# A macaron layer stack on one core: the second attention's front reordered, the shared expert's products interleaved, and added transposes ahead of five stretches

## What was changed

In the second attention, TensorE projects the first four parts, turns the second batch, projects the values of the first batch and the fifth part, and runs the last three projections behind row scores 3, 7 and 11; VectorE and ScalarE follow with their splitting in a new order. ScalarE and GpSimd write the constant rows of slots 2 and 3 ahead of the splitting. SyncE clears the slots' tails in eight pieces, one in each of the first eight units, instead of all at the front, and loads unit 3 ahead of the store of the third half. In the shared expert, `second_half` is divided: the gated tile is turned, then comes the next tile's first product, then the second product. SyncE loads the first four experts ahead of the last two y stores. `keep_busy`, transposes of the identity matrix, is added at five places: both expert stages (one line, two passes), the two attentions and behind the second feed-forward's first half.

```diff
--- before.py
+++ after.py
@@ -155,6 +155,7 @@
         R1 = [W13[:, 6144 + 512 * r:6656 + 512 * r] for r in range(2)]
         SCRATCH = 21
         PIECES = 7
+        LATE = 6
 
         PT = [[W13[:, 1024 * (3 * b + c):1024 * (3 * b + c + 1)].bitcast(BF16).rearrange("p (x t) -> p x t", x=4)
                for c in range(3)] for b in range(B)]
@@ -327,6 +328,12 @@
             def parts_stored(n, b, h):
                 sp.wait_ge(S[f"sp_stored{b}{h}"], STORED * (n + 1))
 
+            def store_tiles(n, lo, hi):
+
+                for t in range(lo, hi):
+                    sp.wait_ge(S["s_y"], n * T + t + 1)
+                    sp.dma_start(y_dram[n][0][t * P:(t + 1) * P, :], X[:, t, :]).then_inc(S["y_stored"], 16)
+
             def experts(n):
                 def load(e, k, first=False):
 
@@ -347,16 +354,11 @@
                     sp.wait_ge(S[f"g_scatter{r}"], (n + 1) * 4 * TOPK * 16)
                 for k in range(NB):
                     load(k, k, True)
+                store_tiles(n, LATE, T)
                 load_weights(ROUTE // SI, NE * C, "w13_tail")
                 with sp.Fori(1, NE // NB) as h:
                     for k in range(NB):
                         load(NB * h + k, k)
-
-            def store_tiles(n):
-
-                for t in range(T):
-                    sp.wait_ge(S["s_y"], n * T + t + 1)
-                    sp.dma_start(y_dram[n][0][t * P:(t + 1) * P, :], X[:, t, :]).then_inc(S["y_stored"], 16)
 
             def load_sum(n):
                 for k, dst in enumerate((X, XN)):
@@ -395,12 +397,14 @@
                 sp.wait_ge(S[f"wo_psum{b}"], 2)
             sp.dma_start(SW13, d["sw13"]).then_inc(S["sw13_in"], 16)
             sp.dma_start(WA[:, :, :], d["wa1"]).then_inc(S["attn1_in"], 16)
-            store_tiles(0)
+            store_tiles(0, 0, LATE)
             experts(0)
             load_sum(0)
 
-            for s in range(2):
-                sp.dma_start(slots[:, :, s, D:], bc(empty[:, s, D:], [P, NE, ROW - D], 1)).then_inc(S["init_rows"], 16)
+            def clear_slots(lo, hi):
+
+                for s in range(2):
+                    sp.dma_start(slots[:, lo:hi, s, D:], bc(empty[:, s, D:], [P, hi - lo, ROW - D], 1)).then_inc(S["init_rows"], 16)
 
             def max_rows(u, slot):
 
@@ -417,8 +421,8 @@
             load_unit(1)
             load_unit(2)
             max_rows(0, 0)
+            load_unit(3)
             store_half(1, 1, 0)
-            load_unit(3)
             max_rows(1, 1)
             store_half(1, 1, 1)
             for b in range(B):
@@ -430,6 +434,8 @@
                 sp.wait_ge(S["u1_scores"], 16 * u + 16)
                 load_unit(u + 4)
                 max_rows(u + 2, (u + 2) % 4)
+                if u < 8:
+                    clear_slots(4 * u, 4 * u + 4)
                 if u < PIECES:
                     load_weights(u * SCRATCH // PIECES, (u + 1) * SCRATCH // PIECES, "w13_in")
             max_rows(14, 2)
@@ -437,7 +443,7 @@
 
             sp.wait_ge(S["u1_va"], UNITS)
             sp.dma_start(SW13, d["sw13"]).then_inc(S["sw13_in"], 16)
-            store_tiles(1)
+            store_tiles(1, 0, LATE)
             experts(1)
             load_sum(1)
             rows = out.rearrange("b n d -> (b n) d")
@@ -462,6 +468,12 @@
                         last = nc.tensor.transpose(PS[:, q if bank is None else bank, o:o + P],
                                                    XN[:, 2 * q + h, c * P:(c + 1) * P], ident[:, :])
                 last.then_inc(S[f"xt_psum{b}"], 1)
+
+            def keep_busy(n, bank):
+
+
+                for _ in range(n):
+                    nc.tensor.transpose(PS[:, bank, 0:P], ident[:, :], ident[:, :])
 
             def ln_pair(n, b, i, bank=None):
                 transpose_pair(LN_TURN[n], b, i, S[f"xn_ready{b}"], TB * n + 2 * i + 2, bank)
@@ -571,6 +583,7 @@
                 ff_base(0)
                 ff_turn_gates(1, 0)
                 ff_add(1, 0)
+                keep_busy(14, 1)
                 ln_transposes(3, 0)
                 pe.wait_ge(S["shared_in"], 32)
                 route_logits(0, 0)
@@ -639,6 +652,7 @@
                         pe.wait_ge(S["a0_full"], T)
                         pe.wait_ge(S["a0_rope"], T)
                         pe.wait_ge(S["a0_v"], T)
+                        keep_busy(14, 4)
                     if pair >= 3:
 
                         pe.wait_ge(S["u0_square"], pair - 2)
@@ -728,7 +742,7 @@
                 last.then_inc(S["s_h"], 1)
 
             def shared(n):
-                def second_half(t):
+                def turn_gated(t):
                     q = n * T + t
                     pe.wait_ge(S["s_g"], q + 1)
                     if t >= 1:
@@ -737,6 +751,9 @@
                         w = min(P, SI - k * P)
                         last = nc.tensor.transpose(PS[0:w, 4, k * P:(k + 1) * P], GSH[t % 2][:, k * P:k * P + w], ident[:, :])
                     last.then_inc(S["s_gt_psum"], 1)
+
+                def second_half(t):
+                    q = n * T + t
                     pe.wait_ge(S["s_gt"], q + 1)
                     if t >= 1:
                         pe.wait_ge(S["s_y"], q)
@@ -751,9 +768,10 @@
                     positions(0, 1)
                 pe.wait_ge(S["g_weight0"], n + 1)
                 for t in range(T):
-                    second_half(t)
+                    turn_gated(t)
                     if t + 2 < T:
                         first_half(n, t + 2)
+                    second_half(t)
 
             def experts(n):
                 def turn_x(e, k, h, fresh=False):
@@ -814,6 +832,9 @@
                         down(e - 1, before, h if k else h - 1, first and k == 1)
                 pe.wait_ge(S["w13_in"], 96 + 48 * PIECES * n)
                 pe.wait_ge(S["s_y"], T * (n + 1))
+                for r in range(2):
+                    pe.wait_ge(S[f"g_scatter{r}"], (n + 1) * 4 * TOPK * 16)
+                keep_busy(12, 3)
                 turn_x(0, 0, 0, True)
                 for k in range(NB):
                     step(k, k, 0, first=True)
@@ -825,12 +846,14 @@
                 down(NE - 1, NB - 1, NE // NB - 1, False)
 
             def attn1():
+                pe.wait_ge(S["y_sum"], 1)
+                keep_busy(16, 4)
                 ln_transposes(4, 0)
                 pe.wait_ge(S["attn1_in"], 16)
-                for r in range(8):
+
+                def project(r):
+
                     b, half, x = r // 4, r // 2 % 2, r % 2
-                    if r == 4:
-                        ln_transposes(4, 1)
                     xt_wait(LN_TURN[4], b, 1)
                     if r >= 2:
                         pe.wait_ge(S["sp_rest"], T + r - 1)
@@ -955,17 +978,23 @@
                             post_first(u, j, m)
 
                 for r in range(4):
+                    project(r)
+                ln_transposes(4, 1)
+                for t in range(TB):
+                    project_v(t)
+                project(4)
+                for r in range(4):
                     xt_wait(LN_TURN[4], r // 2, r % 2)
                 pe.wait_ge(S["stack_pad01"], 1)
                 for z in range(AHEAD):
                     row_scores(z)
-                    if 8 <= z < 16 and z % 2:
-                        project_v((z - 9) // 2)
-                    if z == 19:
+                    if z in (3, 7, 11):
+                        project(5 + z // 4)
+                    elif z == 19:
                         pe.wait_ge(S["sp_rest"], T + 8)
                         turn_maxima(0)
-                    if z >= 20 and z % 2 == 0:
-                        project_v(4 + (z - 20) // 2)
+                    elif z >= 20 and z % 2 == 0:
+                        project_v(TB + (z - 20) // 2)
                 pe.wait_ge(S["a1_v"], T)
                 pe.wait_ge(S["stack_pad23"], 1)
                 for u in range(UNITS):
@@ -1351,8 +1380,11 @@
                     moments(4, b)
                     norm(4, b)
 
-                for r in range(8):
+                def rest1(r):
                     rest(T + r, r % 2, PS[:, 6 + r % 2:7 + r % 2, :], PT[r // 4][0][:, qk_part(r), :], 1)
+
+                for r in range(5):
+                    rest1(r)
 
                 def maximum(z):
                     w, x = z // 16, z % 16
@@ -1458,6 +1490,8 @@
 
                 for z in range(AHEAD):
                     maximum(z)
+                    if z in (6, 10, 16):
+                        rest1(5 + (z - 6) // 4)
                 for u in range(UNITS):
                     unit(u)
                 dve.wait_ge(S["u1_diff"], UNITS - 1)
@@ -1709,29 +1743,22 @@
                     last = act_fn(KS[r][96:128, :, :].rearrange("p m t -> p (m t)"), one[96:128, 0:1].broadcast_to([32, MU * N]),
                                   ACT.Copy)
                 last.then_inc(S["stack_pad01"], 1)
-                deviation(4, 0)
-                evacuate_xt(LN_TURN[4], 0)
-                deviation(4, 1)
-
-                def mid_part(r):
```

(45 more changed lines are left out.)

## The program it belongs to

```python
x = x + 0.5 * lora_ffn(layernorm(x))                      # top 2 of 8
x = x + polynomial_attention(x)
x = x + 0.5 * lora_ffn(layernorm(x))
x = x + 0.5 * moe(layernorm(x))                           # the first shared and routed experts, n = 0
x = x + differential_attention(layernorm(x))              # the second attention, attn1
x = x + 0.5 * moe(layernorm(x))                           # n = 1

# moe: a shared expert, and 32 routed ones of capacity 256, top 6
shared = silu(xf @ sw1) * (xf @ sw3) @ sw2
h  = silu(einsum('ecd,edi->eci', xb, w1)) * einsum('ecd,edi->eci', xb, w3)
ob = einsum('eci,eid->ecd', h, w2)

# differential_attention: 16 heads, two maps of width 8 each
p1 = softmax(einsum('bthd,bshd->bhts', q1, k1) * scaling)
p2 = softmax(einsum('bthd,bshd->bhts', q2, k2) * scaling)
attn = p1 @ v - lambda_full * (p2 @ v)
attn = attn * rsqrt(mean(attn * attn) + EPS) * subln_weight * (1 - LAMBDA_INIT)
return attn.reshape(B, T, 256) @ Wo.T
```

## The kernel as it stood

| | |
|---|---|
| median of 3 runs (lowest to highest) | 952.25 us (951.28 to 952.51) |
| profiled execution, its own time / span | 956.09 us / 954.2 us |
| TensorE matmul busy | 787.8 us, 83% |
| VectorE, ScalarE, GpSimd busy | 523.4, 417.6, 405.4 us |
| mean granted TensorE clock | 0.911 of full speed |
| chain that ended last, by engine | TensorE 55%, DMA 11%, VectorE 11%, issue 10%, ScalarE 6% |

### One profiled run, no edit

How to read it: one execution, slowest core, us unless ns; L and a number is a source line. 1 busy time by engine, 2 the same in 40 slices (tenths; PEclk the granted TensorE clock), 3 DMA queues, 4 the chain that set the end, 5 groups by cost and what they waited for, 6 DMA issues and landing times.

```text
span 954.2 us, 13814 instructions
## 1 busy us (share of the span) xinstructions
PE 787.8 (83%) x4057; PEld 459.3 (48%) x4064; DVE 523.4 (55%) x1372; ACT 417.6 (44%) x851; POOL 405.4 (42%) x494
## 2 busy tenths in 40 slices
PE   6864778767889999965699999988975869999991
PEld 4531235445567777742243323232333647777770
DVE  5896797643123333424388898877754123333341
ACT  3256785421113333352557777766762113333330
POOL 0263000057626767660411222211274715767673
PEclk9985899778989999995799999999996989999996
DMA  8936769623378777749844334211032349777766
GB/s 251 300 105 168 212 141 309 183 82 126 131 208 166 155 157 157 157 72 119 144 99 110 80 92 91 46 24 23 5 110 75 138 138 194 156 163 156 161 116 155
DMA packets 154034, 130.54 MB, mean 137 GB/s; under 512 B 50232, under 2 KB 150136, under 8 KB 153720
## 3 DMA queue, kind: packets, MB, share of 16 engines
q1 hardware_dynamic: 130936, 102.96, 42.7%
q0 software_dynamic: 23040, 26.83, 16.0%
HBM read 78.54 MB, written 55.16 MB: 140 GB/s over the span
## 4 chain that ended last, share of the span: by engine, by line
PE 55%; DMA 11%; DVE 11%; issue 10%; ACT 6%; POOL 4%; SPq 2%; POOLq 0%; ACTq 0%; DVEq 0%
PE PS L785 8%; DMA y1b<-stack_mem,meta_i 6%; PE PS L870 6%; PE PS L886 6%; PE PS L944 6%; PE PS L726 4%; PE PS L789 4%; PE PS L801 3%; PE PS L745 3%; PE PS L804 2%; POOL y1a L1890 2%; PE PS L462 2%; PE PS L767 2%; PE PS L551 2%; DMA parts<-W 2%
## 5 line engine op out<-in xcount | busy, mean ns | idle before, releaser
L1363 DVE TENSOR_REDUCE nm<-PS 128x1 f32<-128x512 f32 x256 | 161.8, 683 | 35.9 <-PE PS L870 35.4
L1788 ACT ACTIVATE e_mem<-PS 128x512 f32<-128x512 f32 x256 | 139.2, 599 | 54.5 <-PE PS L944 53.6
L1310 DVE COPY stack_mem<-PS 128x512 f32<-128x512 f32 x64 | 44.3, 692 | 185.7 <-PE PS L767 185.7
L785 PE MATMUL PS<-stack_mem,W 128*112 128x256 f32 x512 | 139.5, 396 | 3.1 <-DVE stack_mem L1310 3.1
L1874 POOL DMA_INDIRECT xbuf<-W,idx x96 | 94.9, 989 | 93.1 <-issue 83.4
L1682 ACT ACTIVATE stack_mem<-PS,meta_w 128x256 f32<-128x256 f32 x128 | 53.8, 471 | 136.6 <-PE PS L804 136.6
L870 PE MATMUL PS<-stack_mem 96*128 96x512 bf16 x256 | 98.6, 392 | 14.4 <-DMA stack_mem<-parts 7.2
L785 PEld LDWEIGHTS PS<-stack_mem,W 128*112 128x112 f32 x512 | 86.7, 179 | 39.1 <-issue 19.9
L944 PE MATMUL PS<-stack_mem 99*128 99x512 bf16 x256 | 96.6, 383 | 3.0 <-ACT e_mem L1788 2.4
L886 PE MATMUL PS<-e_mem,VA 128*32 128x512 f32 x512 | 68.2, 605 | 0.8 <-ACT e_mem L1788 0.7
L801 PE MATMUL PS<-stack_mem,e_mem 112*128 112x256 f32 x256 | 66.0, 380 | 2.2 <-ACT stack_mem L1682 2.2
(11 more groups left out here) (211 smaller groups left out, 1337.0 us busy)
## 6 DMA issues: line engine op xcount, KB each, us to landing
stack_mem<-xbuf SPq DMA_DIRECT2D x64, 289.0 KB, 3.6
xbuf<-empty SPq DMA_DIRECT2D x2, 4624.0 KB, 27.8
parts<-W SPq DMA_DIRECT2D x64, 128.0 KB
stack_mem<-w_dram SPq DMA_DIRECT2D x128, 64.0 KB
stack_mem<-parts SPq DMA_DIRECT2D x32, 192.0 KB
stack_mem<-parts SPq DMA_DIRECT2D x64, 96.0 KB
stack_mem<-w_dram SPq DMA_DIRECT2D x64, 88.0 KB
W<-w_dram SPq DMA_DIRECT2D x1, 3080.0 KB, 17.3
```

What stands on the lines that cost most here:

```text
L785: last = mm(PS[0:IA, 2 + 2 * (k % 2) + x, 0:CAP], weights(e, c, lo, IA), XBT[k % 2][:, c, :], start=(c == 0), stop=(c == C - 1))
L1310: v.tensor_copy(XBT[k % 2], PS[:, k % 2, :].rearrange("p (c s) -> p c s", c=C)).then_inc(S["e_xbt"], 1)
L1363: v.tensor_reduce(nm[:, w % 2, x // MU, x % MU:x % MU + 1], PS[:, row_bank(z), :], AX_X, ALU.max, negate=True).then_inc(S["u1_maxed"], 1)
L1788: act_fn(E[j % 2][:, m, :], PS[:, y % 3, :], ACT.Exp, scale=SCALE1).then_inc(S["u1_exp"], 1)
```

## Forecast, written ahead of the run

Three waits on the chain that sets the end: second attention's front, first expert in both passes, gap after the first feed-forward half. 12 + 4 + 7.5 + 3 = 26.5 us, from 952.25 to about 926; range 917 to 936.

## Timing with the edit

New time over old: 0.9853, so faster.

The changed kernel takes 938.23 us (936.96 to 939.81 in 4 runs) beside 952.38 us before (951.28 to 953.14 in 4): ratio 0.9853, 95% interval 0.9835 to 0.9871. Timed again on another occasion it took 937.92 us beside 955.13, ratio 0.9827, interval 0.9803 to 0.9851. So it is faster by 14 to 17 us; 26 had been forecast, with 917 to 936 as the range.

What follows compares the result with a forecast made beforehand.

Steps and rivals of the forecast that it cites:

- the front: Second attention, up to its first row score: without the clearing ahead of the stores, that score comes 10 us earlier.
- fewer projections between row scores: Second attention, row scores: fewer projections standing between them give 2 us more, for minus 12 in all there.
- the earlier load: First pass, first expert: its rows loaded near 260.4 instead of 262.0, ahead of the last y store; minus 1.7 us.
- the first expert's clock: First pass: with warm-up in the gap, the first expert's products keep the full clock; minus 2 us or so.
- the dispatch: After the first feed-forward half: 14 transposes shorten the gap; full clock would give 5 us, even odds, counted as minus 3.
- the second pass of the experts: Second expert stage: scatters end seven microseconds before the shared expert, so load and order count; minus 5.5 and 2 us.
- the clock at the front: Second attention's start: warm-up should lift the clock from 0.50 some 4 us sooner, within the 10 us up to the first row score.
- its shorter order: Shared expert: turned order hides 0.66 us in six tiles, nearly 4 us; scatters absorb it in the first pass only.
- The way to lose that the forecast named: Clearing in the units delays stack loads and maxima half a microsecond a unit, stores gain nothing: near 956 us; slower 0.02.

## Review

### Why the prediction was wrong, and which steps held

The main cause of the measured 14 to 17 us is the clearing of the slots, taken from the second attention's front: with it put back alone, the kernel took 951.7 us beside 954.9 before, and the first row score came 34.7 us after the first sum, as before the change (34.2 and 34.6), in place of 23.8. The forecast had the front, with the clearing moved and the clock raised by added transposes, at 10 us up to the first row score, and the traces show 10.6. Read from the wait it was right: TensorE waited for stacked parts, behind stores that shared the DMA with 132-byte writes. The Trainium skill, "DMA: Bandwidth & Descriptors", section Specifications, asks for transfers of at least 512 bytes for line rate. The traces agree: 8,375 of 10,153 packets in that stretch were under 512 bytes, and the clearing's two issues of 528 KB took 22 us to land.

The step that failed most is that fewer projections between row scores would give 2 us more. The stretch from the first row score to unit 0 grew instead, from about 19.9 us to 24.0: 6 us off. The prediction counted projections, seven in place of eight, and not what the three that were moved in drag behind them on the other engines. Nor were they lighter for TensorE: at full clock each took 1.88 us, and each of the four value projections that made room for them 1.03. The eighth part's rest, mid and low parts now fall into the stretch, and GpSimd's low part (1.15 us, itself waiting for the mid part) stood ahead of the split of the first maxima, which TensorE needs for row score 20. With that one low part put behind the split, and nothing else changed, the stretch was 21.0 us and the kernel took 934.7 us, by the ratios 0.4 to 0.7% less than the changed kernel. So this queue was three of the six microseconds. The rest is read from the traces and was not tested. Up to the turn of the first maxima that kernel needed 13.6 us, hardly less than the 14.1 and 13.8 before the change, since the three rests on VectorE are 2 us by their durations (0.68 each) and row score 4 waits for a projection (1.72 us of the chain of waits), as the row scores have three banks only. Behind the turn it needed 7.4 us in place of 5.9, and that goes with the clock: there it was 0.62 and then 0.53 from 468 to 472, and 1.00 in the kernel before from 480 to 490. In the changed kernel TensorE was busy 2.15 of 5 us from 465 to 470, waited for the turn, and had 0.50 from 470 to 474.

The second miss is the first half of the kernel. Forecast were 1.7 us from the earlier load, 2 from the first expert's clock and 3 from the dispatch, 6.7 together; the traces show 3.9. The load came earlier, as said: 2.7 us behind the issue of the last scatter in place of 4.6. But the added transposes there wait for the scatters, and so start with the load itself after 6.6 us of idle TensorE, too late to hold the clock: it was 0.50 through them, and the first expert's products ran at the lower clock in one trace of the changed kernel and at the full one in the other. Behind the first feed-forward half the forecast had 5 us if the added transposes kept the clock up, at even odds. Five traces have these transposes with the same instructions ahead of them. In two the clock was 1.00 from 182 to 184 us and the first scatter came at 194.7 and 195.1; in three it was 0.50 to 0.62 and the scatter came at 196.5 to 197.2. In the three traces without the transposes the scatter came at 196.5 to 196.9. So the odds were about as said, and the prize was mis-sized: 1.5 to 2.2 us and not 5. The Trainium skill, "TensorE: Matmul & The Clock Gate", section "Part 1: The HAM clock gate", says that the same kernel measures different numbers of slow matmuls at its start from one run to the next; these traces show such a difference in the middle of a kernel.

The two misses, 6 and 2.8 us, take the forecast of 26.5 us to the 18 that the traces show. The timed medians are 14.2 and 17.2 us apart; the kernel before alone moved from 952.4 to 955.1 us between these two timings, and why is open.

Right were the second pass of the experts and the clock at the front. The second pass was forecast at 7.5 us and gained 7.4: there the shared expert had ended six microseconds behind the scatters (774.1 and 767.7 us), so its shorter order counted; with the order alone put back the first expert started 3.4 us later, and the kernel took 941.2 us beside 937.9. In the first pass the scatters hid it, as forecast. Without the added transposes the kernel took 947.6 us, so warming is worth some 6 to 9 us: 3 at the front, 3 in the row scores, which then began at the lower clock and which the forecast had not counted, 2 in the second expert stage, the rest not told from chance. The way to lose that the forecast named, that the clearing in the units would slow them by half a microsecond each, did not come: the sixteen units took 217.3 and 217.2 us in place of 216.0 and 217.0.

### What to carry to other kernels

A large transfer of short rows should not stand ahead of a store that the critical path waits for; cut it and put the pieces where nothing waits. When a projection is moved into a stretch, follow all that it feeds through every engine's order, down to the last small operation: what counts is the queue that the next needed result stands in. Work added to raise the clock must run ahead of the work that it is meant for. At the first expert it started only with the load, and the clock was 0.50 through it; at the second attention's front it started 4 us ahead of the first turned tile, while VectorE was still at the layer norm, and the projections ran at 1.00.

### What was not expected of the hardware

The granted clock is not decided by the program alone. With the same instructions ahead of it, the clock behind the first feed-forward half was 1.00 from 182 to 184 us in two executions and 0.50 to 0.62 in three others, and the first scatter moved by up to 2.5 us with it (194.67 and 197.16). Without the added transposes there it was 0.50 in all three traces, so they seem to shift the odds; eight traces are too few to say by how much.
